# Gated cross-attention block on eight cores: stacked high and low values, a new order of steps 1 and 2, another refinement of the last root

## Chip, cores and metric
One Trainium2 chip, all 8 NeuronCores. Each core works on its own 4 of 32 sequences (256 tokens of width 512) with the same program; nothing is exchanged. The metric is the device time of the slowest core in microseconds.

## What is computed
```python
x = x + tanh(g_xattn) * attention(layernorm(x), ctx, ctx, pos, mask, Wq, Wk, Wv, Wo)
x = x + tanh(g_ffn) * (layernorm(x) @ w)          # w: int8 kernel, 64 rows repeated 8 times
# attention: 32 query heads, 8 key/value heads, D = 128, 64 tokens per sequence
q = rope(q @ Wq); k = rope(k @ Wk); v = v @ Wv
p = softmax(where(mask == 0, -1e9, q @ k.T / sqrt(D)))
return (p @ v) @ Wo
# layernorm: (x - mean) / sqrt(var + 1e-5)
```

## The kernel before
The work of a core is laid out in steps g = 0 to 7, one per key/value head (with its 4 query heads), behind a start that loads, turns and normalises the inputs. Nearly every product is made in three passes: each operand a is split into `a_hi` (ScalarE copies it into a rounded format, `high...`) and `a_lo` (VectorE or POOL subtracts, `low...`), and `passes` (lines 553 to 558) multiplies lo x hi, hi x lo, hi x hi. The order on each engine is written out by hand; semaphores join the engines, and an engine that waits holds back all that stands behind it.

One step g, as TensorE runs it (lines 737 to 746): `turn_probs(g-1)` transposes the probabilities into bank `turned_b`, which is also the second bank of the query projection; `scores(g)` (16 small matmuls, waits for POOL's `sum_q`); `project_q(g+1, 0)` and `(g+1, 1)` (24 matmuls of 256 columns each); in steps 1 and 3 a key unit; `result(g-2, t)` (2 x 12 matmuls of 512 columns); `attend(g-1)`, the product of probabilities and values. Between them:
- `scores(g)` -> VectorE `mask_scores`, `negate_maxima` -> ScalarE `exponentials` (8 pieces) -> VectorE `normalise` -> `turn_probs(g)`.
- `project_q(g+1, p)` -> ScalarE `swap_q` (halves of the head swapped) -> POOL `sin_q`, VectorE `cos_q` -> POOL `sum_q` -> `scores(g+1)`. ScalarE's `swap_q(g+1, 0)` stands behind `exponentials(g)`, and `high("Q", g+2, 1)` between the two swaps.
- `turn_probs(g-1)` -> ScalarE `empty_turned` (`p_hi`) -> VectorE `low_probs` (`p_lo`), which stands ahead of `mask_scores(g)` -> `attend(g-1)` -> ScalarE `high_o` -> VectorE `low_o` -> `result`.
- Weights come by DMA from SP into four stage slots in the order of `LOADS`; a slot is free when its `low` is done. POOL makes one half of the low parts of Wo (`low_first_results`), VectorE the other (`low_second_results`).

`attend` (lines 653 to 669): the 128 rows of a tile are two sequences of 64 tokens. Each of 3 passes has two matmuls over 64 rows, one per sequence, into two banks.

After `attend(1)`, PE continues with step 2; in step 1 TensorE does `turn_probs(0)`, `scores(1)`, both `project_q(2, ...)`, the key unit 6 and `attend(0)`, with no `result`.

The tail (from line 762): the result is added to x, its mean and variance are taken, the 512 columns are folded to 128, and a last matmul with the folded int8 weights (`ffn_hi`, `ffn_lo`) is scaled by 1/sqrt(var + eps) and the gate. The root comes from ScalarE; `last_roots` (lines 807 to 815) refines its inverse by one Newton step.

## Time and profile before
| what | value |
|---|---|
| median of 3 runs | 171.9 us (170.61 to 183.64) |
| profiled execution | 171.27 us, its slowest core's span 169.5 us |
| spans of the 8 cores | 167.4 to 169.5 us |
| TensorE busy (matmuls) | 155.8 us, 92% |
| VectorE, ScalarE, POOL busy | 67%, 65%, 54% |
| DMA | 23.19 MB, mean 137 GB/s |

Busy shares are means over the span. In the 40 slices of the page TensorE is at nine tenths or more from the 4th to the 13th, at 3 and 6 tenths in the 14th and 15th, and full from there to the last two; the granted clock is at 5 tenths in the 15th and 16th. A matmul's end is modelled, so the step from one start to the next is its price, not its duration.

### The profile page before, as it was taken

The numbers are of one execution on the slowest core, as the hardware profiler recorded it, in microseconds if no ns is written. First come the engines' busy times: TensorE is split into PE (matmuls) and PEld (weight loads), VectorE is DVE, ScalarE is ACT, GpSimd is POOL, SyncE is SP. The second block draws the span as 40 slices with busy tenths as digits, with TensorE's granted clock in tenths as the row PEclk, the third lists the DMA queues.
The fourth block names the chain that finished last, engine by engine and source line by source line (L and its number), as shares of the span: only waits on it lengthen the run. The fifth ranks groups of instructions, "written<-read, shape, count | busy, mean of one in ns | idle before, by whom it ended". The sixth has DMA issues, their size and how long they took to land.

```text
span 169.5 us, 2851 instructions; the slowest of 8 cores (167.4 to 169.5 us)
## 1 busy us (share of the span) xinstructions
PE 155.8 (92%) x1052; PEld 139.9 (83%) x1052; DVE 113.3 (67%) x158; ACT 110.1 (65%) x260; POOL 91.6 (54%) x63
## 2 busy tenths in 40 slices
PE   6569999999999369999999999999999999999990
PEld 6568799998999269988998899799879979777880
DVE  0338996975997687479956595765655447368294
ACT  3242999889929974794299469658944935993010
POOL 1600049979911996299019973980992498214030
PEclk9987999999999955899999999999999999999998
DMA  5799998677219350727841606437070000000003
GB/s 128 175 254 371 299 336 220 186 228 195 79 33 289 92 209 0 248 37 246 271 195 23 230 0 248 116 135 247 0 248 4 0 0 0 2 4 0 0 2 124
DMA packets 5150, 23.19 MB, mean 137 GB/s; under 512 B 848, under 2 KB 1360, under 8 KB 2960
## 3 DMA queue, kind: packets, MB, share of 16 engines
q1 hardware_dynamic: 4752, 22.61, 42.8%
q0 software_dynamic: 96, 0.26, 0.4%
q8 instruction: 8, 0.13, 0.3%
q10 hardware_dynamic: 288, 0.13, 0.3%
q14 instruction: 6, 0.05, 0.1%
HBM read 22.48 MB, written 0.52 MB: 136 GB/s over the span
## 4 chain that ended last, share of the span: by engine, by line
PE 67%; DVE 12%; ACT 10%; DMA 4%; issue 3%; POOL 1%; SPq 0%; DVEq 0%; POOLq 0%; ACTq 0%
PE bank L556 19%; PE bank L558 18%; PE bank L557 18%; PE bank L637 7%; ACT probs L447 4%; DMA stage<-in_wk 4%; PE bank L667 3%; DVE wq_lo L844 2%; ACT wo_hi L384 2%; DVE wo_lo L876 2%; PE bank L649 1%; DVE o_lo L908 1%; ACT o_hi L384 1%; DVE soft L897 1%; DVE p_lo L859 1%
## 5 line engine op out<-in xcount | busy, mean ns | idle before, releaser
L328 POOL TENSOR_TENSOR q_swap<-q_swap,sin_q_t 128x512 f32<-128x512 f32 x16 | 22.1, 1382 | 34.3 <-ACT q_swap L384 34.3
L556 PE MATMUL bank<-xt_hi,wq_lo 128*128 128x256 f32 x128 | 37.6, 294 | 0.0
L558 PE MATMUL bank<-xt_hi,wq_hi 128*128 128x256 f32 x128 | 36.8, 288 | 0.0
L557 PE MATMUL bank<-xt_lo,wq_hi 128*128 128x256 f32 x128 | 36.8, 287 | 0.0
L447 ACT ACTIVATE probs<-probs,soft 128x64 f32<-128x64 f32 x64 | 21.4, 335 | 16.0 <-DVE soft L897 16.0
L342 POOL TENSOR_TENSOR q_rot<-q_rot,q_swap 128x512 f32<-128x512 f32 x16 | 28.2, 1764 | 1.3
L556 PE MATMUL bank<-wo_hi,o_lo 128*128 128x512 f32 (+1 forms) x68 | 26.5, 389 | 0.1
L557 PE MATMUL bank<-wo_lo,o_hi 128*128 128x512 f32 (+1 forms) x68 | 26.0, 383 | 0.0
L558 PE MATMUL bank<-wo_hi,o_hi 128*128 128x512 f32 (+1 forms) x68 | 26.0, 382 | 0.0
L556 PEld LDWEIGHTS bank<-xt_hi,wq_lo 128*128 128x128 f32 x128 | 25.3, 198 | 0.0
L557 PEld LDWEIGHTS bank<-xt_lo,wq_hi 128*128 128x128 f32 x128 | 25.2, 197 | 0.0
L558 PEld LDWEIGHTS bank<-xt_hi,wq_hi 128*128 128x128 f32 x128 | 25.2, 197 | 0.0
L348 POOL TENSOR_TENSOR wo_lo<-stage,wo_hi 128x1024 fp32r<-128x1024 f32 x8 | 19.5, 2436 | 7.4 <-ACT wo_hi L384 7.4
L844 DVE TENSOR_TENSOR wq_lo<-stage,wq_hi 128x1024 fp32r<-128x1024 f32 x16 | 22.1, 1378 | 1.7 <-ACT wq_hi L384 1.7
L384 ACT ACTIVATE q_swap<-bank 64x512 f32<-64x512 f32 x32 | 19.0, 593 | 3.8 <-PE bank L558 1.8
L876 DVE TENSOR_TENSOR wo_lo<-stage,wo_hi 128x1024 fp32r<-128x1024 f32 x8 | 15.6, 1946 | 7.6 <-ACT wo_hi L384 7.6
L637 PE MATMUL bank<-k_rot,q_rot 128*128 128x64 f32 x128 | 17.2, 292 | 2.4 <-POOL q_rot L342 2.4
L637 PEld LDWEIGHTS bank<-k_rot,q_rot 128*128 128x128 f32 x128 | 16.5, 209 | 2.9 <-POOL q_rot L342 2.8
L384 ACT ACTIVATE o_hi<-bank 128x512 fp32r<-128x512 f32 x16 | 8.6, 591 | 13.5 <-PE bank L667 13.5
L384 ACT ACTIVATE wq_hi<-stage 128x1024 fp32r<-128x1024 f32 x16 | 16.9, 1062 | 0.1
L384 ACT ACTIVATE wo_hi<-stage 128x1024 fp32r<-128x1024 f32 x16 | 16.3, 1053 | 0.1
L556 PEld LDWEIGHTS bank<-wo_hi,o_lo 128*128 128x128 f32 x68 | 12.8, 188 | 3.1 <-DVE o_lo L908 0.5
(123 smaller groups left out, 303.1 us busy)
## 6 DMA issues: line engine op xcount, KB each, us to landing
stage<-in_wq SPq DMA_DIRECT2D x8, 1024.0 KB, 7.1
stage<-in_wo SPq DMA_DIRECT2D x8, 1024.0 KB, 5.7
...
```

What stands on the lines that cost most here:

```text
L328: nc.gpsimd.tensor_tensor(sw, sw, across(sin_q_t, 2), ALU.mult).then_inc(q_sin_ok, 1)
L342: nc.gpsimd.tensor_tensor(rotated(p), rotated(p), by_head(q_swap[:, p, :]), ALU.add).then_inc(q_ok, 1)
L348: nc.gpsimd.tensor_tensor(lo, raw, hi.bitcast(F32), ALU.subtract).then_inc(wo_lo_ok[0], 1)
L384: return nc.scalar.activation(to, what, ACT.Copy)
L447: ins = nc.scalar.activation(by_row()[:, n, :], by_row()[:, n, :], ACT.Exp, bias=soft[:, 0, n:n + 1], accum_out=soft[:, 1, n:n + 1])
L556: nc.tensor.matmul(to, a_lo, b_hi, start=start, stop=False)
L557: nc.tensor.matmul(to, a_hi, b_lo, start=False, stop=False)
L558: return nc.tensor.matmul(to, a_hi, b_hi, start=False, stop=stop)
L637: ins = nc.tensor.matmul(st_b[:, at:at + SEQ], q_rot[:, p, b], k_rot[:, (g // KU) % 2, g % KU, b * SEQ:(b + 1) * SEQ], start=True, stop=True)
L667: ins = nc.tensor.matmul(o_b[half][:, toks], v[own, u, t, cols], p[own, toks], start=first, stop=last)
L844: nc.vector.tensor_tensor(lo, raw, hi.bitcast(F32), ALU.subtract).then_inc(w_lo_ok[kind], 1)
L876: nc.vector.tensor_tensor(lo, raw, hi.bitcast(F32), ALU.subtract).then_inc(wo_lo_ok[1], 1)
```

## The change
- `v_hi`, `v_lo` become `v_both`: for each sequence (half) the 64 rows of its high values and, on the other 64 partitions, the low ones. `p_hi` holds the probabilities of one half on both sets of 64 partitions (POOL copies them across, `both_halves`), `p_lo` the low ones on its own 64 and zero on the others. So `attend` makes two passes over 128 rows instead of three over 64. `high_values`, `low_values`, `empty_turned`, `low_probs` each make two instructions over 64 partitions.
- `ffn_hi`, `ffn_lo` lie in `wv_hi`, `wv_lo`, which are free later than the own tensors were, so the FFN's centred weights are made after value unit 5; the gate is multiplied in there.
- Steps 1 and 2 are ordered anew on all engines; `project_q(3, 0)` stands ahead of `turn_probs(1)`.
- The last root r is refined as r + v/r (factor 2 in `centre`), with v from POOL and eps as ScalarE's bias; the table load for the root stands behind `high_o(7)`.

```diff
+VALUES_LOW = [(0, 0), (0, 1), (1, 1), (1, 0)]
-        v_hi, v_lo = (sb(n, [P, KV // VU, TILES, VU * D], F32R) for n in ("v_hi", "v_lo"))
+        v_both = sb("v_both", [P, KV // VU, TILES, 2, VU * D], F32R)
-        p_hi, p_lo = (sb(n, [P, TILES * PAIRS * P], F32R) for n in ("p_hi", "p_lo"))
+        p_hi, p_lo = (sb(n, [P, TILES, 2, PAIRS * P], F32R) for n in ("p_hi", "p_lo"))
...
+            nc.gpsimd.memset(p_lo[:, :, :, :].bitcast(F32), 0.0).then_inc(p_zero, 1)
+            def both_halves(g):
+                pool.wait_ge(p_hi_ok, g + 1)
...
+                pool.wait_ge(wo_lo_ok[0], max(g, 1))
+                for half in range(2):
+                    nc.gpsimd.tensor_copy(p_hi[half_rows(1 - half), :, half, :],
+                                          p_hi[half_rows(half), :, half, :].bitcast(F32)).then_inc(p_twice_ok, 1)
+                    pool.wait_ge(p_twice_ok, 2 * g + half + 1)
...
             sum_k(1)
+            low_first_results(0)
             for g in range(1, KV):
+                both_halves(g - 1)
...
-                low_first_results(g - 1)
+                if g > 1:
+                    low_first_results(g - 1)
+            both_halves(KV - 1)
             low_first_results(KV - 1)
...
-                copy(p_hi[:, :], turned_b[:, :]).then_inc(p_hi_ok, 1)
+                for half in range(2):
+                    own = half_rows(half)
+                    ins = copy(p_hi[own, :, half, :], turned_view()[own])
+                ins.then_inc(p_hi_ok, 1)
...
             exponentials(0)
-            act.wait_ge(ffn_done, 1)
-            copy(ffn_hi[:, :], o_b[0][:, :]).then_inc(ffn_hi_ok, 1)
...
                 if g == 1:
                     high_keys(2)
+                    high("Q", 3, 0)
+                    act.wait_ge(gate_ok, 1)
+                    act.wait_ge(ffn_done, 1)
+                    nc.scalar.activation(ffn_hi[:, :], o_b[0][:, :], ACT.Copy, scale=gates[:, 3:4]).then_inc(ffn_hi_ok, 1)
+                    high("O", 0, 0)
...
                 swap_q(g + 1, 0)
+                if g == 1:
+                    swap_q(g + 1, 1)
...
-            nc.scalar.activation(warm_out[:, :], warm[:, :], ACT.Sqrt)
             empty_turned(KV - 1)
...
             high_o(KV - 1)
+            nc.scalar.activation(warm_out[:, :], warm[:, :], ACT.Sqrt)
...
+                pe.wait_ge(p_twice_ok, 2 * (g + 1))
                 for t in range(TILES):
                     toks = slice(t * w, (t + 1) * w)
-                    for v, p, first, last in ((v_lo, p_hi, True, False), (v_hi, p_lo, False, False),
-                                              (v_hi, p_hi, False, True)):
-                        for half in range(2):
-                            own = half_rows(half)
-                            ins = nc.tensor.matmul(o_b[half][:, toks], v[own, u, t, cols], p[own, toks],
-                                                   start=first, stop=last)
+                    for half in range(2):
+                        for p in (p_lo, p_hi):
+                            ins = nc.tensor.matmul(o_b[half][:, toks], v_both[:, u, t, half, cols], p[:, t, half, :],
+                                                   start=p is p_lo, stop=p is p_hi)
...
             attend(0)
+
+            project_q(3, 0)
             for g in range(2, KV - 1):
                 turn_probs(g - 1)
                 scores(g)
-                project_q(g + 1, 0)
+                if g > 2:
+                    project_q(g + 1, 0)
...
                 chain(f_link, nc.vector.reciprocal(inv, root))
-                chain(f_link, nc.vector.tensor_tensor(a, inv, inv, ALU.mult))
-                chain(f_link, nc.vector.tensor_tensor(b, a, var, ALU.mult))
-                chain(f_link, nc.vector.tensor_scalar(a, b, -0.5, 1.5, ALU.mult, ALU.add))
-                chain(f_link, nc.vector.scalar_tensor_tensor(inv, inv, gates[:, 3:4], a, ALU.mult, ALU.mult))
+                dve.wait_ge(last_var, TILES)
+                chain(f_link, nc.vector.tensor_tensor(ratio, var, inv, ALU.mult))
+                chain(f_link, nc.vector.tensor_tensor(both, ratio, root, ALU.add))
+                chain(f_link, nc.vector.reciprocal(inv, both))
...
             normalise(0)
+            low("Q", 2, 0)
+            low("Q", 2, 1)
+            low_probs(0)
+            mask_scores(1)
+            negate_maxima(1)
+            low_values(1, 1)
+            low_keys(2)
+            low_values(1, 0)
 
             dve.wait_ge(ffn_hi_ok, 1)
...
+            low("Q", 3, 0)
             for g in range(1, KV):
...
                 if g == 1:
-                    low_keys(2)
-                if g + 2 < KV:
-                    low("Q", g + 2, 0)
+                    cos_q(2, 0)
+                    cos_q(2, 1)
                 normalise(g)
...
-            dve.wait_ge(f_link, 5)
-            variance(0, TILES)
             low_fold(1)
```

## Rows read from the trace of the kernel before
**Rows 1.** TensorE's waits: engine line, waited for, us in total, times, longest
```profile
PE bank L637 <- POOL q_rot L342: 2.4, 1, 2.4
PE bank L649 <- DVE q_rot L885: 1.9, 1, 1.9
```
**Rows 2.** Stretches of core 4: from:to, us, each engine's busy time, PEclk, DMA, GB/s
```profile
55.70:60.60 4.90, 0.69 (x6) 0.42 (x4) 3.13 (x4) 4.83 (x8) 4.74 (x5) 0.85 0.44 130
60.60:69.50 8.90, 8.87 (x42) 8.87 (x43) 6.91 (x9) 4.47 (x19) 5.80 (x3) 0.51 0.28 95
```
**Rows 3.** The same view of core 1
```profile
60.30:66.80 6.50, 6.47 (x30) 6.47 (x31) 5.57 (x7) 3.01 (x11) 5.79 (x3) 0.51 0.06 24
12.00:15.00 3.00, 1.20 (x5) 1.03 (x6) 2.21 (x3) 0.49 (x1) 0.00 (x0) 1.00 1.05 407
```
**Rows 4.** TensorE's timeline (start us, us, line, tiles), scores of steps 2 to 5
```profile
60.63 3.68 PE L637 MATMUL bank<-k_rot,q_rot 128*128 128x64 f32 x16 [2.38 <-POOL q_rot L342]
...
79.30 1.90 PE L637 MATMUL bank<-k_rot,q_rot 128*128 128x64 f32 x16
...
96.69 1.90 PE L637 MATMUL bank<-k_rot,q_rot 128*128 128x64 f32 x16
...
111.36 2.00 PE L637 MATMUL bank<-k_rot,q_rot 128*128 128x64 f32 x16
```
**Rows 5.** Timelines of VectorE and POOL in step 4
```profile
98.14 0.68 DVE L859 TENSOR_TENSOR p_lo<-bank,p_hi 128x512 fp32r<-128x512 f32 x1
98.74 0.68 DVE L891 TENSOR_TENSOR probs<-bank,cap 128x512 f32<-128x512 f32 x1
...
109.17 2.15 POOL L342 TENSOR_TENSOR q_rot<-q_rot,q_swap 128x512 f32<-128x512 f32 x1
```
**Rows 6.** Timelines of VectorE and POOL where both read SBUF twice
```profile
149.02 1.22 DVE L876 TENSOR_TENSOR wo_lo<-stage,wo_hi 128x1024 fp32r<-128x1024 f32 x1
...
152.78 2.58 DVE L876 TENSOR_TENSOR wo_lo<-stage,wo_hi 128x1024 fp32r<-128x1024 f32 x1 [1.20 <-ACT wo_hi L384]
...
151.88 2.40 POOL L348 TENSOR_TENSOR wo_lo<-stage,wo_hi 128x1024 fp32r<-128x1024 f32 x1 [6.58 <-ACT wo_hi L384]
...
55.48 1.40 DVE L844 TENSOR_TENSOR wq_lo<-stage,wq_hi 128x1024 fp32r<-128x1024 f32 x1 [0.34 <-ACT wq_hi L384]
...
55.88 2.13 POOL L342 TENSOR_TENSOR q_rot<-q_rot,q_swap 128x512 f32<-128x512 f32 x1
```
**Rows 7.** TensorE's timeline around one attention product, and two 256-column passes
```profile
138.98 0.39 PE L558 MATMUL bank<-wo_hi,o_hi 128*128 128x512 f32 x1
139.30 0.39 PE L667 MATMUL bank<-p_hi,v_lo 64*128 64x256 f32 x2
...
140.20 0.66 PE L649 MATMUL bank<-ident,probs 128*128 128x128 f32 x4
...
162.10 0.28 PE L557 MATMUL bank<-wo_lo,o_hi 128*128 128x256 f32 x1
162.22 0.28 PE L558 MATMUL bank<-wo_hi,o_hi 128*128 128x256 f32 x1
```
**Rows 8.** Groups by line and shape: busy us, mean ns, idle before
```profile
L384 ACT ACTIVATE q_swap<-bank 64x512 f32<-64x512 f32 x32 | 19.0, 593 | 3.8 <-PE bank L558 1.8 <-POOL q_rot L342 1.3
...
L384 ACT ACTIVATE p_hi<-bank 128x512 fp32r<-128x512 f32 x8 | 4.8, 600 | 0.0
...
L328 POOL TENSOR_TENSOR q_swap<-q_swap,sin_q_t 128x512 f32<-128x512 f32 x16 | 22.1, 1382 | 34.3 <-ACT q_swap L384 34.3
...
L293 POOL MEMSET ident<- 128x128 f32 x1 | 0.2, 204 | 0.0
```
**Rows 9.** VectorE's timeline in step 1
```profile
48.35 0.68 DVE L859 TENSOR_TENSOR p_lo<-bank,p_hi 128x512 fp32r<-128x512 f32 x1
...
54.45 0.69 DVE L885 TENSOR_TENSOR q_rot<-bank,cos_q_t 128x512 f32<-128x512 f32 x1 [0.35 <-ACT q_swap L384]
```
**Rows 10.** VectorE's timeline in the tail
```profile
163.97 0.17 DVE L795 TENSOR_SCALAR norm<-mean_var 128x2 f32<-128x2 f32 x1
```

More of the change, by code:

```diff
@@ L122, in build @@
         ffn_i = k_rot[:, 1, 0, 0:E // 4].bitcast(I32)
-        ffn_f = p_hi[:, :]
+        ffn_f = p_hi[:, 0].rearrange("p a n -> p (a n)")
         centre = sb("centre", [P, P], F32R)
-        ffn_hi, ffn_lo = (sb(n, [P, E], F32R) for n in ("ffn_hi", "ffn_lo"))
+        ffn_hi, ffn_lo = wv_hi[:, 0, :], wv_lo[:, 0, :]
         fold_hi, fold_lo = (xt_hi[:, n, :].rearrange("p (t n) -> p t n", t=TILES) for n in range(2))
@@ L292, in _ @@
             nc.gpsimd.memset(warm[:, :], 0.0).then_inc(warm_ok, 1)
+            nc.gpsimd.memset(eps[:, :], EPS).then_inc(eps_ok, 1)
             nc.gpsimd.memset(ident[:, :], 0.0).then_inc(ident_ok, 1)
@@ L441, in high_values @@
                 act.wait_ge(v_done, TILES * u + t + 1)
-                copy(v_hi[:, u, t, :], v_from(u, t)[:, :]).then_inc(v_hi_ok, 1)
+                for half in range(2):
+                    own = half_rows(half)
+                    ins = copy(v_both[own, u, t, half, :], v_from(u, t)[own, :])
+                ins.then_inc(v_hi_ok, 1)
             def exponentials(g):
@@ L453, in empty_turned @@
                 need(act, pv_done, g)
-                copy(p_hi[:, :], turned_b[:, :]).then_inc(p_hi_ok, 1)
+                for half in range(2):
+                    own = half_rows(half)
+                    ins = copy(p_hi[own, :, half, :], turned_view()[own])
+                ins.then_inc(p_hi_ok, 1)
             def high_o(g):
@@ L489, in _ @@
             act.wait_ge(ffn_in, 16)
[L490 removed]
+            copy(ffn_f, ffn_i[:, :].bitcast(I8)).then_inc(ffn_f_ok, 1)
             high_keys(1)
@@ L543, in high_fold, with last_sqrt @@
                 copy(fold_hi[:, t, :], fold_b[t][:, 0:P]).then_inc(f_hi, 1)
-            for t in range(TILES):
-                high_fold(t)
-            roots(0, TILES, 2)
+            def last_sqrt(t, link):
+                act.wait_ge(f_link, link)
+                nc.scalar.activation(norm[:, 1, t:t + 1], mean_var[:, t, 1:2], ACT.Sqrt, bias=eps[:, :]).then_inc(root_ok, 1)
+            act.wait_ge(eps_ok, 1)
+            high_fold(0)
+            last_sqrt(0, 2)
+            high_fold(1)
+            last_sqrt(1, 5)
             act.wait_ge(f_out, 2)
@@ L964, in _ @@
             normalise(0)
-            dve.wait_ge(ffn_hi_ok, 1)
-            nc.vector.tensor_tensor(ffn_lo[:, :], o_b[0][:, :], ffn_hi[:, :].bitcast(F32),
-                                    ALU.subtract).then_inc(ffn_lo_ok, 1)
-            low_values(1, 0)
-            low("Q", 2, 0)
-            low_values(1, 1)
-            low("Q", 2, 1)
+            low("Q", 2, 0)
[6 more added lines that the diff above has]
+            low_values(1, 0)
+            dve.wait_ge(ffn_hi_ok, 1)
+            dve.wait_ge(gate_ok, 1)
+            nc.vector.scalar_tensor_tensor(ffn_lo[:, :], o_b[0][:, :], gates[:, 3:4], ffn_hi[:, :].bitcast(F32),
+                                           ALU.mult, ALU.subtract).then_inc(ffn_lo_ok, 1)
+            low("Q", 3, 0)
             for g in range(1, KV):
@@ L975, in _ @@
                     low_o(g - 2)
-                low_probs(g - 1)
-                mask_scores(g)
-                negate_maxima(g)
+                    low_probs(g - 1)
+                    mask_scores(g)
+                    negate_maxima(g)
+                    if g + 2 < KV:
+                        low("Q", g + 2, 0)
                 if g == 1:
-                    low_keys(2)
-                if g + 2 < KV:
-                    low("Q", g + 2, 0)
+                    cos_q(2, 0)
+                    cos_q(2, 1)
                 normalise(g)
-                if g + 1 < KV:
+                if 1 < g and g + 1 < KV:
                     cos_q(g + 1, 0)
@@ L987, in _ @@
                     low("Q", g + 2, 1)
-                if g + 1 < KV:
+                if 1 < g and g + 1 < KV:
                     cos_q(g + 1, 1)
```

58 lines of the change are left out of this document (41 added, 17 removed).

## Prediction

> **What bounds the kernel now.** Read the granted clock and span of the cores first, then the page's 40 slices, then TensorE's waits, then the timelines of single engines around each wait. All numbers are core 4's, the slowest (169.5 us), unless another core is named. TensorE is busy nearly throughout. It loses time at one place in the middle: after the attention product of step 0 it waits 1.9 us for `cos_q` (the turned probabilities share a bank with the projection) and 2.4 us for POOL's rotated queries [rows 1]. In that gap it works 0.69 of 4.90 us, and then runs 8.9 us at a mean clock of 0.51, so at 1.2 GHz and not 2.4: 8.9 x 0.49 = 4.4 us lost [rows 2]. Core 1 lost 6.5 x 0.49 = 3.2 us there [rows 3]. So the place costs 4.3 us of waiting and 3.2 to 4.4 us of slow clock.
>
> The second thing to see is what the scores wait for from step to step. Call S2, S3... the starts of `scores(2)`, `scores(3)`...: 60.63, 79.30, 96.69, 111.36 [rows 4]. POOL's last rotation for step 5 runs from 109.17 for 2.15 us, to 111.32 [rows 5], and S5 is 111.36. Step 4's work on TensorE takes just as long, so the chain scores, mask, maxima, exponentials, swaps, cosine, rotation has no slack there. It runs 111.36 - 98.74 = 12.6 us from `mask_scores` to the next scores. The mask itself stands behind `low_probs` on VectorE (98.14, then 98.74) [rows 5].
>
> The third: a VectorE instruction with two SBUF inputs and a POOL instruction don't run at once; who began first goes on. `low_second_results` takes 1.22 us alone, but 2.58 us when it begins at 152.78 under POOL's 151.88 + 2.40 = 154.28: it ends 1.08 us after POOL does [rows 6]. The other way round, POOL's rotation at 55.88 takes 2.13 us instead of about 1.3, since `low` began at 55.48 and ended at 56.88 [rows 6]. `mask_scores`, `cos_q`, `low_probs`, `low_values` read PSUM and are not held up (0.6 to 0.7 us).
>
> **The attention product itself.** It was 12 matmuls over 64 rows in 6 pairs that run together; it becomes 8 over 128 rows. A 512-column pass began at 138.98 and takes 2 x 0.117 us, so the product has the time from 139.21 to the next transposes at 140.20: 0.99 us [rows 7]. One 256-column pass over 128 rows costs 0.117 (162.10, 162.22) [rows 7], eight cost 0.94. Gain 0.05 each; it counts only in steps that TensorE sets (3, 6, 7): 0.15 us. In the rows about 0.09 us are lost at each change between 64 and 128 rows (139.21 to 139.30). The Trainium skill, "TensorEngine Tiling (Array Packing)", Key Properties, says that changing the tiling mode drains the engine. By that rule alone, two changes fewer in each of eight products would give 8 x 0.18 = 1.4 us; the rows have two passes more (0.23 us) to set against it, and I go by the rows.
>
> **What stacking costs elsewhere.** `empty_turned`, `low_probs`, `high_values` and `low_values` each become two instructions over 64 partitions. ScalarE's swaps over 64 partitions take 0.59 us, its copies over 128 take 0.60 [rows 8]: half the partitions save nothing, so each split adds about 0.6 us on ScalarE and 0.6 on VectorE. POOL gets two copies of 64x512 per step. No such copy is in the trace: between 0.20 (a memset a quarter as long) and 1.38 us (two inputs, 128x512) [rows 8]. I take 0.6, nearer to one input. The Trainium skill, "GPSIMD Engine Reference", section 3.1, gives 1.03 cycles at 1.2 GHz per element for short bodies: 0.44 us each as an estimate, which would take 0.3 us off the tail and nothing elsewhere. In steps 3 to 6 POOL does them where it idles before the swaps, so they cost nothing; at 1.38 us each the last product would wait 0.9 us.
>
> **Steps 4 to 6.** Mask now waits for a longer `empty_turned` (+0.5) and `low_probs` (+0.6), of which the earlier wait for `low_o` hides little: +0.95 us on a chain without slack. In step 4 TensorE waits that long. In step 5 it doesn't: S5 came late, so products and `low_probs` lie earlier relative to the scores. Step 6 has 0.9 us slack. So +0.95 us once.
>
> **The new order of steps 1 and 2.** Moved: `project_q(3,0)` (24 passes, 2.8 us) into the gap; on ScalarE `high(Q,3,0)`, the FFN copy and `high(O,0,0)` ahead of the exponentials; `low_first_results(0)` and `both_halves(0)` ahead of POOL's rotations; on VectorE two split `low_values` (2.4), `low_keys` (1.2), `ffn_lo` (0.75) and `low(Q,3,0)` (1.1) ahead of `cos_q(2,0)`. SP's DMAs keep their order, but each waits for the `low` that frees its stage slot: O1's, behind `low(Q,3,1)`, is free at 62.3 in the schedule below, and first used at about 75, so no transfer is late. Forward from the trace, with rows 6 applied:
> - VectorE: `low_probs(0)` at 48.5 as before (48.35 [rows 9]), two parts to 49.7; maxima to 51.05; exponentials 51.1 to 53.9 on ScalarE; `low_values(1,1)` to 52.2; `low_keys(2)`, twice behind POOL (`low_first_results(0)` 50.3 to 52.7, first copy), to 54.3; `low_values(1,0)` to 55.5; `ffn_lo` to 56.2; `low(Q,3,0)`, briefly behind POOL, to 57.4; `cos_q(2,0)` to 58.05. Before, it began at 54.45 [rows 9].
> - POOL then: rotations of pair 0 to 59.35, then alternately with `normalise(1)` and `low(Q,3,1)`: pair 1 ends at 63.6. S2 = 63.7, 3.1 us later than before, with 2.8 us of projection already done. TensorE still idles 0.6, 0.65, 0.95 and 2.4 us.
> - VectorE: `low(Q,3,1)` to 62.3, `cos_k(2)`, `low_second_results(0)` behind POOL to 64.7, `low_o(0)` to 65.9, `low_probs(1)` to 67.1. Mask at 67.1. From there the 12.6 us of step 4, less 0.4 us as the keys and not the larger results contend: S3 = 79.3, what it was.
> - TensorE's work in step 2 is now only 1.75 + 2.8 + 5.6 + 0.94 + 0.5 = 11.6 us, so it is through at 75.3 and waits 4 us for S3.
>
> So the stall isn't removed but is late by a step: q(3,0) fills the gap before S2 and leaves one before S3, as the scores follow the chain and not TensorE. The clock fell in the gap of rows 2, 4.9 us with only the transposes in it; the gap ahead of S3 is nearly as long and as empty, so I expect it to fall again, now in step 3, where TensorE has 17.4 us of work and sets the pace. The loss is that of rows 2 and 3: 3.2 to 4.4 us (3.2 taken), on top of an S3 that held the old loss already.
>
> **Smaller ones.** The variance step and one of five chained tiny operations go: `variance` begins at 163.97, but the root waited also for `high_fold(1)`; the chain gains 0.25 us [rows 10]. The table load behind `high_o(7)` frees 0.5 us, which the split copy takes. At the end `low_first_results(7)` starts after the copies, and VectorE's `low_second_results(7)` behind it: +0.4. Tail +0.15. Two early splits delay the second values chunk by 0.1. FFN gate folded into `ffn_hi`: under other work.
>
> **Sum.** S3 0, clock +3.2, step 4 +0.95, products -0.15, tail and start +0.2: +4.2 us on the profiled execution of 171.27 us (span 169.5 and 1.8 around it) = 175.4 us. The median of the runs is 171.9; the profiled one is 0.4% below it.
>
> **Rivals.**
> - A, the forecast: S3 as before, clock falls in step 3: 175.4, own range 173 to 178 (4.4 for the clock, copies at 1.38: +2.1). Chance 0.50.
> - B: the clock doesn't fall in step 3, or falls already around S2, where chain and not TensorE sets the pace and the slow passes vanish in the 4 us wait. Then 175.4 - 3.2 = 172.2. For it: core 1 worked 1.20 of 3.00 us and stayed at 2.4 GHz [rows 3]. Against: all cores fell in the gap of rows 2. Chance 0.22.
> - C: VectorE and POOL don't meet so unluckily. With no holding up at all `cos_q(2,0)` begins 0.9 us earlier, S2 is 61.0, mask 63.8, S3 75.9, and the wait of 3.4 us drops no clock: -3.4 + 0.95 + 0.05 = -2.4: 168.9. Chance 0.14.
> - D, the other side: the gap shrinks by the whole 2.8 us of `project_q(3,0)`, the clock stays up, and S3 has no stall: 171.27 - 2.8 - 4.4 + 0.9 = 165.0. It decides if the mask starts 2 us behind S2 and the way from it to the next scores is at most 9.5 us instead of 12.2. Against: that way is exponentials 2.8, two swaps and a copy 3.4, mask and maxima 1.4, rotation 2.6 at the least, 10.2 together. Chance 0.14.
>
> A change is measurable here from about 2%, 3.4 us. Over it lie most of A (0.42), D and a little of C (0.18 faster); B, the rest of A and C are within (0.40). Leaving out D and A's last us gives 167.5 to 177.8.
>
> **What would show it.** S2 near 63.7 and S3 near 79.3 with TensorE waiting 3 to 4 us for POOL's `q_rot` before S3; 0.5 clock behind S3; `cos_q(2,0)` behind 57 us; S4 to S5 at 15.6 us; copies on POOL of about 0.6 us; products of 0.94 us. S3 before 76 us, or no wait ahead of it, breaks the forecast; so does a VectorE `low` that runs at full speed beside POOL.

## The result and the profile after

| what | before | after |
|---|---|---|
| median of 5 runs each | 171.9 us | 177.85 us (177.28 to 184.85) |
| ratio | | 1.035, interval 1.028 to 1.042: slower |
| slowest core's span, profiled | 169.5 us | 175.6 us |
| TensorE busy | 155.8 us, 92% | 157.2 us, 90% |
| VectorE, ScalarE, POOL busy | 67%, 65%, 54% | 72%, 68%, 60% |
| share of TensorE in the chain that ended last | 67% | 29% |

The ratio and every comparison below leave out runs in which the cores of one die showed a lower clock; without them the two medians are 171.4 and 177.4 us. The slowest core after is core 3; core 1 shows the common course. Its TensorE timeline (start us, us, line, tiles, idle before and releaser) shows the starts of `scores(2)`, `scores(3)` and `scores(5)`, called S2, S3 and S5 as in the prediction, to be read beside [rows 4], and the second matmul group that waits in step 2, `project_q(3, 1)`:

```profile
63.43 2.00 PE L688 MATMUL bank<-k_rot,q_rot 128*128 128x64 f32 x16 [1.77 <-POOL q_rot L352]
67.11 0.55 PE L607 MATMUL bank<-xt_hi,wq_lo 128*128 128x256 f32 x1 [1.68 <-DVE p_lo L920]
...
79.46 1.90 PE L688 MATMUL bank<-k_rot,q_rot 128*128 128x64 f32 x16
...
114.06 2.00 PE L688 MATMUL bank<-k_rot,q_rot 128*128 128x64 f32 x16 [1.35 <-POOL q_rot L352]
```

Stretches of core 1, from:to, us, busy time of TensorE, its weight loads, VectorE, ScalarE and POOL, granted clock, DMA share, GB/s; they answer [rows 2, 3]:

```profile
63.40:79.40 16.00, 14.29 (x76) 13.09 (x77) 12.82 (x15) 9.91 (x27) 11.44 (x9) 0.79 0.60 189
65.70:72.60 6.90, 5.49 (x25) 5.52 (x26) 4.86 (x8) 4.12 (x19) 2.57 (x4) 0.51 0.77 223
79.40:98.10 18.70, 17.47 (x127) 16.20 (x125) 14.49 (x16) 12.55 (x31) 11.48 (x8) 1.00 0.53 175
98.10:114.00 15.90, 14.62 (x102) 13.28 (x100) 11.50 (x15) 12.81 (x32) 13.67 (x10) 1.00 0.37 127
```

Read these first: the clock is at its lower level (1.2 GHz) from 65.7 to 72.6, and at full speed in step 3. It fell 2.3 us behind the wait of 1.8 us ahead of S2 and at the start of the wait of 1.7 us, which ended at 67.11. S3 comes at 79.46 with no wait ahead of it. Step 3 takes 18.7 us and step 4 15.9, where TensorE's own work was 17.4 and 14.7 [rows 4]. TensorE's waits on core 1 (us in total, times, longest), beside [rows 1]:

```profile
PE bank L688 <- POOL q_rot L352: 3.4, 3, 1.8
PE bank L607 <- DVE p_lo L920: 3.4, 3, 1.7
PE bank L607 <- POOL wo_lo L372: 0.4, 1, 0.4
```

The wait for `p_lo` is new. `project_q(g+1, 1)` writes the bank that holds the turned probabilities, so it waits until `low_probs(g-1)` has read them. In step 2 the projection that used to stand between the two has moved away, and `low_probs` is now two instructions. The move alone, with the old product, gives a wait of up to 0.97 us there (e2, e4). Groups by line and shape (busy us, mean ns), beside [rows 8]:

```profile
L364 POOL CAST p_hi<-p_hi 64x512 fp32r<-64x512 f32 x16 | 12.0, 750 | 6.9 <-ACT p_hi L416 5.6 <-POOL wo_lo L372 0.2
L920 DVE TENSOR_TENSOR p_lo<-bank,p_hi 64x512 fp32r<-64x512 f32 x16 | 11.0, 686 | 1.9 <-ACT p_hi L416 1.8
L416 ACT ACTIVATE p_hi<-bank 64x512 fp32r<-64x512 f32 x16 | 9.4, 590 | 2.5 <-PE bank L700 2.4
```

On these two engines half the partitions cost what all do: 686 ns against 0.68 us on VectorE [rows 5], 590 against 600 on ScalarE.

Step 3, VectorE's timeline, then POOL's (core 1). `mask_scores(3)` is at 85.33, 5.9 us behind S3, with hardly a gap on VectorE from 76.26 on. The last line is from step 1 of the kernel before (core 4):

```profile
76.26 3.25 DVE L898 TENSOR_TENSOR wk_lo<-stage,wk_hi 128x512 fp32r<-128x512 f32 x2 [0.81 <-ACT wk_hi L416]
79.42 3.37 DVE L939 TENSOR_TENSOR wo_lo<-stage,wo_hi 128x1024 fp32r<-128x1024 f32 x1
82.72 1.27 DVE L971 TENSOR_TENSOR o_lo<-bank,o_hi 128x512 fp32r<-128x512 f32 x2
83.92 1.38 DVE L920 TENSOR_TENSOR p_lo<-bank,p_hi 64x512 fp32r<-64x512 f32 x2
85.33 0.69 DVE L954 TENSOR_TENSOR probs<-bank,cap 128x512 f32<-128x512 f32 x1
...
77.34 1.61 POOL L352 TENSOR_TENSOR q_rot<-q_rot,q_swap 128x512 f32<-128x512 f32 x1
78.91 2.81 POOL L372 TENSOR_TENSOR wo_lo<-stage,wo_hi 128x1024 fp32r<-128x1024 f32 x1
...
50.26 1.28 DVE L844 TENSOR_TENSOR wk_lo<-stage,wk_hi 128x512 fp32r<-128x512 f32 x2
```

`low_keys(3)` takes 3.25 us where the pair took 1.28 in step 1 of before, `low_second_results(1)` 3.37 where one costs 1.22 [rows 6]. Both stand beside POOL instructions (77.34 and 78.91 on); the second ends 1.07 us behind POOL's 81.72, as in rows 6. The Trainium skill, "SBUF — State Buffer", Terms, says of the port pair that VectorE and GpSimd share that the loser "**fully blocks**". This trace agrees with that rule.

The tail of core 1, POOL and VectorE:

```profile
154.58 1.28 POOL L364 CAST p_hi<-p_hi 64x512 fp32r<-64x512 f32 x2 [4.78 <-ACT p_hi L416]
155.94 2.40 POOL L372 TENSOR_TENSOR wo_lo<-stage,wo_hi 128x1024 fp32r<-128x1024 f32 x1
...
154.55 1.39 DVE L920 TENSOR_TENSOR p_lo<-bank,p_hi 64x512 fp32r<-64x512 f32 x2 [0.46 <-ACT p_hi L416]
156.58 2.84 DVE L939 TENSOR_TENSOR wo_lo<-stage,wo_hi 128x1024 fp32r<-128x1024 f32 x1 [0.64 <-ACT wo_hi L416]
159.45 1.29 DVE L971 TENSOR_TENSOR o_lo<-bank,o_hi 128x512 fp32r<-128x512 f32 x2
```

### The profile page after: what moved, and what is told of

It is laid out like the page before. It is cut to its first block, busy times and chain, and to the rows that moved or that the text cites. A ratio compares the mean times of both kernels' runs of the same rounds, so it can differ in the third digit from the quotient of the medians.

```text
span 175.6 us, 2852 instructions; the slowest of 8 cores (173.3 to 175.6 us)
## 1 busy us (share of the span) xinstructions
PE 157.2 (90%) x1020; PEld 142.1 (81%) x1020; DVE 125.7 (72%) x168; ACT 119.0 (68%) x273; POOL 105.4 (60%) x83
## 4 chain that ended last, share of the span: by engine, by line
PE 29%; DVE 22%; ACT 17%; issue 13%; DMA 8%; POOL 6%; SPq 3%; DVEq 0%; ACTq 0%; POOLq 0%
PE bank L607 8%; DMA stage<-in_wq 8%; PE bank L608 8%; PE bank L609 8%; ACT probs L482 7%; DVE wq_lo L898 4%; ACT q_swap L416 3%; DVE p_lo L920 3%; POOL q_rot L352 3%; DVE wo_lo L939 2%; PE bank L688 2%; DVE o_lo L971 2%; POOL q_swap L338 2%; DVE wk_lo L898 2%; ACT wo_hi L416 2%
## 5 line engine op out<-in xcount | busy, mean ns | idle before, releaser
L607 PE MATMUL bank<-xt_hi,wq_lo 128*128 128x256 f32 x128 | 38.4, 300 | 4.0 <-DVE p_lo L920 2.9
L482 ACT ACTIVATE probs<-probs,soft 128x64 f32<-128x64 f32 x64 | 21.5, 336 | 18.6 <-DVE soft L960 18.5
L352 POOL TENSOR_TENSOR q_rot<-q_rot,q_swap 128x512 f32<-128x512 f32 x16 | 29.1, 1821 | 3.4 <-DVE q_rot L948 2.2
L608 PEld LDWEIGHTS bank<-xt_lo,wq_hi 128*128 128x128 f32 x128 | 25.7, 201 | 0.0
L898 DVE TENSOR_TENSOR wq_lo<-stage,wq_hi 128x1024 fp32r<-128x1024 f32 x16 | 24.2, 1515 | 1.9 <-ACT wq_hi L416 1.9
L688 PE MATMUL bank<-k_rot,q_rot 128*128 128x64 f32 x128 | 16.7, 286 | 3.6 <-POOL q_rot L352 3.6
L688 PEld LDWEIGHTS bank<-k_rot,q_rot 128*128 128x128 f32 x128 | 15.9, 202 | 4.6 <-POOL q_rot L352 4.6
L416 ACT ACTIVATE q_swap<-bank 64x512 f32<-64x512 f32 x32 | 18.9, 591 | 0.9 <-PE bank L609 0.5
L364 POOL CAST p_hi<-p_hi 64x512 fp32r<-64x512 f32 x16 | 12.0, 750 | 6.9 <-ACT p_hi L416 5.6
```

The lines of the kernel that those rows point to most:

```text
L352: nc.gpsimd.tensor_tensor(rotated(p), rotated(p), by_head(q_swap[:, p, :]), ALU.add).then_inc(q_ok, 1)
L364: nc.gpsimd.tensor_copy(p_hi[half_rows(1 - half), :, half, :], p_hi[half_rows(half), :, half, :].bitcast(F32)).then_inc(p_twice_ok, 1)
L416: return nc.scalar.activation(to, what, ACT.Copy)
L482: ins = nc.scalar.activation(by_row()[:, n, :], by_row()[:, n, :], ACT.Exp, bias=soft[:, 0, n:n + 1], accum_out=soft[:, 1, n:n + 1])
L607: nc.tensor.matmul(to, a_lo, b_hi, start=start, stop=False)
L608: nc.tensor.matmul(to, a_hi, b_lo, start=False, stop=False)
```

## The account by steps

The same events are in every kernel: the starts of the scores (S1 to S7), of `turn_probs(7)` (T7), of the first `add_result` (R) and the end. Each column is the difference of two of them, read from the timelines, the median over a run's cores (six of them in e3). The last column is good to about 0.05 us. Shown are all kernels, so that each experiment below can point at its row.

| kernel | S1 | S1-S2 | S2-S3 | S3-S4 | S4-S5 | S5-S6 | S6-S7 | S7-T7 | T7-R | R-end |
|---|---|---|---|---|---|---|---|---|---|---|
| before | 44.1 | 16.10 | 17.68 | 17.39 | 14.69 | 14.69 | 14.64 | 8.50 | 10.59 | 9.72 |
| after | 44.1 | 19.36 | 16.02 | 18.68 | 15.91 | 14.58 | 14.97 | 9.05 | 11.67 | 9.43 |
| e1 root | 43.6 | 16.28 | 18.02 | 17.31 | 14.69 | 14.69 | 14.60 | 8.50 | 10.25 | 9.64 |
| e2 hoist | 43.9 | 16.12 | 15.09 | 18.25 | 14.69 | 14.69 | 14.66 | 8.50 | 10.61 | 9.72 |
| e3 stack | 43.6 | 19.21 | 17.53 | 17.54 | 15.90 | 14.57 | 15.03 | 9.06 | 12.19 | 9.67 |
| e4 order, root | 43.9 | 16.83 | 15.01 | 18.53 | 14.70 | 14.69 | 14.60 | 8.50 | 10.24 | 9.74 |
| e5 | 44.1 | 19.30 | 14.72 | 18.44 | 15.06 | 14.58 | 14.51 | 8.66 | 11.20 | 9.42 |
| e6 | 44.5 | 19.34 | 15.67 | 19.04 | 15.91 | 15.32 | 15.02 | 9.06 | 11.49 | 9.43 |
| e7 | 44.4 | 19.30 | 14.49 | 17.31 | 15.51 | 14.72 | 14.53 | 8.98 | 11.67 | 9.41 |
| e8 | 43.9 | 16.34 | 14.17 | 17.41 | 14.58 | 14.69 | 14.62 | 8.50 | 10.22 | 9.67 |
| e9 | 43.6 | 19.09 | 15.69 | 19.04 | 15.91 | 16.05 | 15.03 | 9.05 | 11.28 | 9.46 |
| e10 | 43.8 | 19.08 | 15.56 | 19.15 | 15.91 | 15.33 | 15.01 | 9.05 | 11.69 | 9.43 |
| e11 | 43.7 | 17.06 | 15.47 | 18.43 | 14.85 | 14.72 | 14.51 | 8.41 | 10.22 | 9.43 |
| e12 | 43.8 | 16.34 | 14.18 | 17.31 | 14.59 | 14.68 | 14.51 | 8.41 | 10.18 | 9.65 |
| e13 | 44.2 | 19.09 | 15.70 | 19.15 | 15.67 | 14.71 | 14.61 | 9.06 | 11.05 | 9.50 |
| e14 | 43.8 | 18.75 | 15.07 | 18.32 | 15.08 | 14.58 | 14.50 | 8.69 | 10.98 | 9.55 |

## Experiments, first round: the parts of the change alone

The theory after the result: the stacking's added vector instructions cost the time, by way of VectorE's queue; the slow clock is a by-product without a price. The rival: the new order and the slow clock cost it.

**e1_root.** The kernel before with the change's root alone.
```diff
-            roots(0, TILES, 2)
+            nc.gpsimd.tensor_scalar(norm[:, 0, 0:1], mean_var[:, 0, 1:2], EPS, None, ALU.add)   # and tile 1
+            last_sqrt(0, 2)   # and (1, 5); table load behind high_o(7)
+                chain(f_link, nc.vector.tensor_tensor(ratio, var, inv, ALU.mult))
```


> The kernel before with the last root as r + v/r, the gate in the FFN matrix, the centre doubled and the table load behind high_o(7); order and product as before. Theory (the chain was read rightly): the way from the first add_result to the last add_ffn shortens by 0.25 us from 5.7 us, the rest stays: ratio 0.997 to 1.000. Rival (the tail's loss of 1.3 us in the changed kernel comes from the root and the moved table load, not from the stacked product): 0.5 to 1 us slower than before, ratio 1.003 to 1.006, and turn(7) to end 20.7 us instead of 20.3.

169.94 and 170.24 us beside 170.55 and 171.18 before. The gain is 0.4 us in the steps' sum of the tail (T7-R 0.34, R-end 0.08). The shorter chain lies in R-end, where the theory had 0.25 us and 0.08 came. Of this edit only the moved table load lies in T7-R, so it is the likely source of the 0.34. The rival falls.

**e2_hoist.** One line of TensorE's order moved in the kernel before.
```diff
             attend(0)
+            project_q(3, 0)
             for g in range(2, KV - 1):
                 turn_probs(g - 1)
                 scores(g)
-                project_q(g + 1, 0)
+                if g > 2:
+                    project_q(g + 1, 0)
```


> The kernel before with one thing moved: TensorE's project_q(3,0) stands ahead of turn_probs(1). S2 is then set by the same chain as before and starts at 60.6 us (the wait before it 2.8 us shorter). Theory: project_q(3,0) isn't on the scores' chain; from S2 the chain needs about 15 us to S3, so S3 is at 75.5 to 76.5 us instead of 79.3, with TensorE waiting for it 0 to 3 us: ratio 0.98 to 0.985 if the clock stays up, 0.995 to 1.0 if it falls in step 3 instead of step 2. Rival (S3 is set by a chain that begins before S2 and TensorE's work never mattered): S3 stays at 79.3 and the ratio is 1.0 whatever the clock does.

Ratio 0.989 (0.983 to 0.995), 169.15 us. S2 to S3 shrinks by 2.6 us, as the theory says; the rival falls. But step 3 gives 0.9 us back, which the theory didn't have, and the ratio is above its 0.98 to 0.985. Timelines of TensorE, first core 0, whose clock stayed up, then core 4, whose clock was at 0.50 from 62.2 to 69.0:

```profile
59.24 2.00 PE L637 MATMUL bank<-k_rot,q_rot 128*128 128x64 f32 x16 [1.19 <-POOL q_rot L342]
74.07 2.00 PE L637 MATMUL bank<-k_rot,q_rot 128*128 128x64 f32 x16 [1.46 <-POOL q_rot L342]
92.65 1.90 PE L637 MATMUL bank<-k_rot,q_rot 128*128 128x64 f32 x16
...
60.64 2.25 PE L637 MATMUL bank<-k_rot,q_rot 128*128 128x64 f32 x16 [1.25 <-POOL q_rot L342]
76.05 1.90 PE L637 MATMUL bank<-k_rot,q_rot 128*128 128x64 f32 x16
94.07 1.90 PE L637 MATMUL bank<-k_rot,q_rot 128*128 128x64 f32 x16
```

S2 to S4 is 92.65 - 59.24 = 33.41 us on the one and 94.07 - 60.64 = 33.43 on the other. On all eight cores it lies between 33.2 and 33.5, on the four whose stretch of slow clock was 6.8 us long as on the four that had none. So something else than TensorE's rate sets S4 here, and the loss is hidden. The stacked kernels show the same: in e10 the slow stretch was 3.4 us long on two cores and 6.8 on six, and S2 to S4 is 34.7 to 34.8 us on all eight.

**e3_stack.** The product stacked in the kernel before (its order, its root; the FFN's matrix is made behind the last value unit, as it lies in the values' space).
```diff
+                pe.wait_ge(p_twice_ok, 2 * (g + 1))
-                    for v, p, first, last in ((v_lo, p_hi, True, False), (v_hi, p_lo, False, False),
-                                              (v_hi, p_hi, False, True)):
+                    for half in range(2):
+                        for p in (p_lo, p_hi):
...
+                both_halves(g - 1)   # and the four splits, as in the change
```


> The kernel before with its own order and its own root, but the product over 128 rows with stacked high and low values (copies split by halves, two copies on POOL a step); the FFN matrix lies in the values' space and is therefore made only behind the last values unit. Theory (the stacking costs nearly all): each step whose scores wait for low_probs grows by 0.5 to 1.3 us, the tail by 1 us: 4 to 6 us slower, ratio 1.023 to 1.035. Rival (the new order costs nearly all): under 2 us slower, ratio below 1.012.

177.45 us beside 170.55 and 171.18: 6.6 us more, above the theory's 4 to 6. The row has +3.1 in step 1 and +1.2 in step 4, as after.

**e4_order_root.** The changed kernel with the old product.
```diff
-                both_halves(g - 1)
-                for half in range(2):
-                    own = half_rows(half)
-                    ins = copy(p_hi[own, :, half, :], turned_view()[own])
+                copy(p_hi[:, :], turned_b[:, :]).then_inc(p_hi_ok, 1)
```


> The changed kernel with its new order of steps 1 and 2 and its root, but the product of before over 64 rows (no split copies, no copies on POOL). Theory (stacking costs all and the order gains a little): S2 near 61.5 us, S3 near 77, S4 to S5 14.7 as before: 169 to 171 us, ratio 0.985 to 0.995. Rival (the new order costs): S3 at 79 and the ratio 1.0 to 1.02.

169.67 and 170.2 us: about 1 us faster than before. S1 to S2 is only 0.7 us longer than before (16.83 against 16.10), S3 1.9 us earlier in the row. The theory holds, but for S3 to S4: 18.5 us here too, without any stacking, so most of the 1.3 us that step 3 lost comes with the new order, as in e2. S2 (60.7) and S3 (75.7) came 0.8 and 1.3 us earlier than forecast. Taken together the new order and the root still gain; the stacking costs the rest, e4 to after 7 us.

## Second round: what of the stacking costs, and what sets step 3

**e5_half_low_probs.**
```diff
                 if g == 0:
                     dve.wait_ge(p_zero, 1)
-                for half in range(2):
+                for half in range(1):   # in low_probs: half of p_lo stays zero
```


> The changed kernel with only the first of the two instructions of low_probs in every step (the low part of the second sequence's probabilities is left out and stays zero; the number of matmuls is the same). It takes 0.7 us off VectorE ahead of each mask and off each wait of project_q(g+1,1) for p_lo. Theory (the split of low_probs is on the chain in steps 1, 2 or 3, and 4): S1 to S2, S2 to S4 and S4 to S5 shorten by 0.6 to 0.7 each (19.3, 34.7, 15.9 us now), 2 us in all, ratio 1.021 to 1.026. Rival (ScalarE's split empty_turned and POOL's copies carry the loss, low_probs is covered by other waits): under 0.7 us in all, ratio 1.031 or more.

Ratio 1.012 (1.005 to 1.019) against after's 1.035: 4 us less, twice the theory's 2. The rival falls. The theory misses in step 1 (0.06 us freed), holds in step 4 (0.85 for 0.6 to 0.7), and is too small in step 2 and silent on step 6 and the tail (1.3, 0.5, and 0.9 with S7-T7). With this edit the slow stretch in steps 1 and 2 is 3.4 us long on every core and not 6.8.

**e6_small_copies.**
```diff
+                    few = slice(0, PAIRS * P if g == 0 else 4)
-                    nc.gpsimd.tensor_copy(p_hi[half_rows(1 - half), :, half, :],
+                    nc.gpsimd.tensor_copy(p_hi[half_rows(1 - half), :, half, few],
```


> The changed kernel with POOL's two copies of 64x512 cut to 64x4 a piece in all steps but the first (the rest of the copied high probabilities is left out; same number of instructions). Theory (POOL's copies matter only at the end, where low_first_results(7) and through it low_second_results(7) stand behind them): turn(7) to the first add_result 10.7 us instead of 11.7, everything before it within 0.3 us, ratio 1.028 to 1.03. Rival (VectorE's two-input instructions are held up behind the copies in every step): S2 to S4 shortens by over 1 us as well, ratio below 1.025.

Ratio 1.037 (1.030 to 1.043). Both miss: the tail gains 0.2 us, the rest nothing. `low_first_results(7)` waits for ScalarE's `wo_hi` then, not for the copies. So POOL's copies behind the first product's pair are worth 0.2 us by themselves, all in the tail; the first pair, which e6 leaves whole, is tried in e10.

**e7_probs_first.**
```diff
+                    if g == KV - 1:
+                        low_o(g - 2)
-                    low_o(g - 2)
                     low_probs(g - 1)
                     mask_scores(g)
                     negate_maxima(g)
+                    if g < KV - 1:
+                        low_o(g - 2)
+                    if g == 3:
+                        low_second_results(1)   # was at the end of step 2
...
+                if 1 < g < KV - 1:              # ScalarE: high_o(g - 2) now behind empty_turned(g - 1)
+                    high_o(g - 2)
```


> The changed kernel with another order of what exists: ScalarE's empty_turned(g-1) ahead of high_o(g-2), VectorE's low_probs(g-1), mask and maxima ahead of low_o(g-2), and low_second_results(1) behind the maxima of step 3. Theory (S3, S4 and S5 are set by VectorE's queue ahead of the mask, not by TensorE and its clock): mask(3) comes 2 us behind S3 instead of 5.9, S3 to S4 falls from 18.6 to about 17.5 and S4 to S5 from 15.9 to 14.8, S2 to S3 by about 1 us: 3 us in all, 174.5 to 175, ratio 1.012 to 1.02. Rival (TensorE at half its rate around S2 sets S3 and S4): S2 to S4 stays at 34.7, ratio 1.028 or more.

Ratio 1.016 (1.009 to 1.023), 173.87 us. S3 to S4 falls to TensorE's own 17.3, S2 to S3 by 1.5 us, S4 to S5 by only 0.4 where 1.1 was expected. The rival falls: S2 to S4 is 31.8 us, not 34.7. VectorE's timeline of step 3, core 4, where S3 is at 78.25:

```profile
75.52 3.23 DVE L900 TENSOR_TENSOR wk_lo<-stage,wk_hi 128x512 fp32r<-128x512 f32 x2 [0.79 <-ACT wk_hi L416]
78.67 1.38 DVE L922 TENSOR_TENSOR p_lo<-bank,p_hi 64x512 fp32r<-64x512 f32 x2
80.29 0.69 DVE L956 TENSOR_TENSOR probs<-bank,cap 128x512 f32<-128x512 f32 x1 [0.23 <-PE bank L690]
```

The mask is 2.0 us behind S3, and waits for the scores and not for its engine. `low_keys(3)` still takes 3.23 us ahead of it; what moved is `low_o(1)` and `low_second_results(1)`. In step 4 the mask is still 2.9 us behind S4 (95.57; 2.1 before, 3.4 after):

```profile
95.77 1.20 ACT L416 ACTIVATE p_hi<-bank 64x512 fp32r<-64x512 f32 x2 [3.79 <-PE bank L702]
96.99 1.39 DVE L922 TENSOR_TENSOR p_lo<-bank,p_hi 64x512 fp32r<-64x512 f32 x2 [3.75 <-ACT p_hi L416]
98.42 0.69 DVE L956 TENSOR_TENSOR probs<-bank,cap 128x512 f32<-128x512 f32 x1
```

The two split instructions stand one behind the other between the transposes and the mask, and this reordering doesn't take them away: that is the 0.8 us by which step 4 stays longer than before. With the queue out of the way the slow clock does get a price: S2 to S4 is 31.8 us on the six cores with a slow stretch of 3.4 us or none, and 32.3 and 32.9 on the two where it was 6.8.

**e8_hoist_root_first.** The kernel before with the edits of e1, e2 and e7.
```diff
+            project_q(3, 0)          # e2
+                if 1 < g < KV - 1:   # e7's order
+                    low_o(g - 2)
+                if g == 3:
+                    low_second_results(1)
```


> The kernel before with the three things that cost nothing: project_q(3,0) ahead of turn_probs(1), the new root, and the order of e7 (probabilities and mask ahead of the attention results' split, low_second_results(1) behind the maxima of step 3); product over 64 rows. Theory: S3 is as in e2 (14.9 to 15.5 us behind S2), and S3 to S4 falls from e2's 18.6 to 17.4, TensorE's own work: 167.0 to 168.2 us, ratio 0.975 to 0.982. Rival (once VectorE's queue is out of the way the clock lost around S2 is no longer hidden): cores that fell lose 2 to 3 us against those that didn't, and the slowest core gives 169 us or more, ratio 0.99.

Ratio 0.979 (0.972 to 0.986), 166.86 us: faster than both kernels, as the theory said (its 167.0 to 168.2 was a little high). Five of the eight cores stayed at 2.4 GHz in all the middle. Three had a slow stretch of 3.4 us, which cost 0 to 0.3 us, so the rival's 2 to 3 us didn't come; a stretch of 6.8 us, as in e7, didn't occur here.

## Third round: the remainder

**e9_half_values**, **e10_first_copies.** Step 1's added work on VectorE and on POOL, one at a time. These two and e11, e13 and e14 also clear `p_hi` and `v_both` on POOL at the start, so that what they leave out is zero.
```diff
-                for half in range(2):
+                for half in range(2 if u == 0 else 1):          # e9, low_values
...
+                    few = slice(0, 4 if g == 0 else PAIRS * P)   # e10, both_halves
```


> The changed kernel with only the first of the two instructions of low_values for the second pair of heads' values (unit 1, two tiles, both in step 1; the low part of the second sequence's values there is left out). It takes 1.4 us off VectorE between the maxima of step 1 and cos_q(2,0). Theory (S2 is 2.5 us later than with the same order and an unsplit product because VectorE's queue ahead of cos_q(2,0) is longer): S1 to S2 falls from 19.3 to 18.0 to 18.6 us, less than 1.4 since low_keys(2) can't pass POOL's first copies. Rival (S2 waits for ScalarE's split copies and POOL's copies, not for VectorE): S1 to S2 stays at 19.3.

> The changed kernel with POOL's two copies of 64x512 in the first product cut to 64x4 a piece (the rest of the copied high probabilities of step 0 is left out). Theory (low_keys(2) is held up behind the copies, 52.07 to 54.09 us): S1 to S2 falls by 0.3 to 0.7 from 19.3 us, since the second low_keys runs 0.8 us earlier and POOL's first rotation no longer hangs on the copies. Rival (the copies cost nothing in step 1 either): S1 to S2 within 0.1 of 19.3.

176.65 us for e9; 177.1 us and ratio 1.037 (1.028 to 1.046) for e10. S1 to S2 falls by 0.27 and 0.28 us: e9's theory misses, e10's is just short of its 0.3. That is little of the 2.5 us between e4 and after. That two so different cuts free the same amount has a reason, shown at e13.

**e11_no_extras.** All four splits and the copies cut down at once.
```diff
-                for half in range(2):
+                for half in range(1):                            # in all four
+                    few = slice(0, 4)
```


> The changed kernel with every second instruction of the splits left out (low_values, high_values, low_probs, empty_turned: half of their results stay zero) and POOL's copies cut to 64x4 a piece in all steps; the product's eight matmuls, its waits and the order of the work stay. Theory (the change loses its time in the added vector instructions alone): the times between the scores are those of e4, 16.8, 15.0, 18.5, 14.7, 14.6 to 14.7, 14.5 us, tail 10.2, and the slowest core gives 169 to 170 us, ratio 0.985 to 0.995. Rival (part of the loss comes from the product itself, its weights or its waits): 171 us or more, with S5 to S6 and S6 to S7 above e4's.

168.85 and 168.98 us, beside 170.08 to 171.95 before. The row is e4's within 0.25 us in all columns but S2-S3 (+0.46) and R-end (-0.31). The rival falls: the 7 us between e4 and after are these instructions, and not the product over 128 rows.

**e12_product128.** The kernel of e8 with a product of eight matmuls over 128 rows from the operands that are there; it sums both sequences' rows, so its result isn't the attention's.
```diff
+                    for half in range(2):
+                        for v, p in ((v_lo, p_lo), (v_hi, p_hi)):
+                            ins = nc.tensor.matmul(o_b[half][:, toks], v[:, u, t, cols], p[:, toks],
```


> The kernel of e8 with its product over 128 rows in eight matmuls, from the operands that are there (both sequences' rows are summed in one pass, so the product isn't the attention's; no instruction is added elsewhere). It prices the product alone, in a kernel in which TensorE sets steps 3 to 7. Theory (by the rows 8 x 0.117 us against 0.99, and two fewer gaps): S5 to S6 falls from 14.69 to 14.58, 0.05 to 0.11 us in each of eight products, 0.3 to 0.6 us in all, ratio 0.974 to 0.978. Rival (each change between 64 and 128 rows drains TensorE and costs more than the gap in the rows shows): 1.2 to 1.6 us less than e8, ratio 0.97 or below, S5 to S6 at 14.5 or less.

Ratio 0.975 (0.967 to 0.982) against e8's 0.979; the median of spans 163.8 against 164.0. In three of the columns that TensorE sets the product gains 0.10 (S3-S4), 0.11 (S6-S7) and 0.09 us (S7-T7); S4-S5 and S5-S6, for which the theory had a gain, stay within 0.01. TensorE's timeline around one product, e8 (core 2):

```profile
119.19 0.39 PE L573 MATMUL bank<-wo_hi,o_hi 128*128 128x512 f32 x1
119.51 0.39 PE L682 MATMUL bank<-p_hi,v_lo 64*128 64x256 f32 x2
...
120.42 0.66 PE L664 MATMUL bank<-ident,probs 128*128 128x128 f32 x4
```

and e12 (core 2):

```profile
119.00 0.40 PE L573 MATMUL bank<-wo_hi,o_hi 128*128 128x512 f32 x1
119.23 0.28 PE L680 MATMUL bank<-p_lo,v_lo 128*128 128x256 f32 x1
...
120.19 0.60 PE L664 MATMUL bank<-ident,probs 128*128 128x128 f32 x4
```

The gap of 0.09 us ahead of the product (0.32 instead of 0.23) goes and the added passes take half of it back, which leaves 1.19 us for 1.23; the transposes behind, which no longer follow a 64-row product, take 0.60 for 0.66. The Trainium skill, "TensorEngine Tiling (Array Packing)", Key Properties, says that a change of mode drains the engine; the gap agrees with it. But two such gaps of the rows are 0.18 us a product, and 0.10 came.

**e13_half_scalar**, **e14_half_rest.** e11 in two complementary parts: ScalarE's splits (e13), VectorE's and POOL's (e14).
```diff
-                for half in range(2):
+                for half in range(1):   # e13: empty_turned, high_values; e14: low_probs, low_values, and few = slice(0, 4)
```


> The changed kernel with only the first of the two copies of every high_values and every empty_turned on ScalarE (half of the high parts stay zero); VectorE's splits and POOL's copies stay whole. e11 without any extras had S1 to S2 at 17.1 us and turn(7) to the first add_result at 10.2; the changed kernel has 19.3 and 11.7. Theory (ScalarE's splits push high(O,0,0) back, with it POOL's low_first_results(0), and with that VectorE's low_keys(2), which can't run beside it): S1 to S2 falls to 18.0 us or less, and the tail by 0.5 us, since high(O,7,0) stands behind the split. Rival (VectorE's own added instructions make the chain in step 1): S1 to S2 stays above 18.9.

> The complement of e13: ScalarE's splits stay whole, VectorE does only the first half of every low_values and low_probs, POOL's copies are cut to 64x4 a piece in all steps (the rest of these results is left out). Theory (one part alone doesn't free step 1, since the three engines hand the delay on to each other): S1 to S2 falls to about 18.3 us, so that the gains of e13 and e14 add up to e11's 2.3 us; S4 to S5 at 15.0 us as in e5, or below. Rival (VectorE's and POOL's parts are all of it): S1 to S2 at e11's 17.1.

174.72 and 172.18 us, beside 170.47 to 171.07 before. In step 1 e13 frees 0.27 us and e14 0.61, where both at once (e11) free 2.3. e13's theory (S1 to S2 at 18.0 or less) misses and its rival's number (above 18.9) comes, but e14 speaks against that rival's cause: with VectorE's and POOL's parts cut, S1 to S2 is still 18.75, above e14's theory (18.3) and far above its rival (17.1). Why the parts don't add up stands in the rows ahead of `cos_q(2, 0)`: `low("Q", 3, 0)` on VectorE and `sin_q(2, 0)` on POOL, first e13, then e11 (core 4 of both, S1 at 44.27 and 43.89):

```profile
55.76 1.60 DVE L902 TENSOR_TENSOR wq_lo<-stage,wq_hi 128x1024 fp32r<-128x1024 f32 x1
54.98 1.29 POOL L341 TENSOR_TENSOR q_swap<-q_swap,sin_q_t 128x512 f32<-128x512 f32 x1 [2.50 <-ACT q_swap L419]
...
53.24 1.22 DVE L903 TENSOR_TENSOR wq_lo<-stage,wq_hi 128x1024 fp32r<-128x1024 f32 x1
53.74 1.87 POOL L341 TENSOR_TENSOR q_swap<-q_swap,sin_q_t 128x512 f32<-128x512 f32 x1 [1.86 <-ACT q_swap L420]
```

In e13 `low` begins while POOL runs and ends 1.09 us behind it (57.36, POOL 56.27). So it is on all eight cores of e9, e13 and e14 and on seven of e10 (1.08 to 1.09 us): however much is cut ahead of it, `low` can't end sooner than that, and three different cuts give the same 19.1 us (in e14 `sin_q` itself begins 0.3 us earlier). Only when so much is cut that `low` begins before `sin_q` does it run in 1.22 us, and `cos_q` starts 2.5 us earlier; that is so on all cores of e11, and of e4. In T7-R the two nearly add up: 0.62 and 0.69, together 1.45.

## Why the prediction was wrong

The direction was right. 175.4 us were forecast and 177.85 came, just above the 177.8 at which the stated range ended. The largest term, though, never came, and others that were missing or too small stood in its place. By its own steps:

- **S2 near 63.7, `cos_q(2,0)` near 57, S3 near 79.3.** Measured on core 1: 63.43, 57.35, 79.46. The forward schedule with the blocking of [rows 6] held: the mask of step 2 is at 66.99 for 67.1, and POOL's last rotation for step 3 ends at 78.95. But the sign that was named with it, a wait of 3 to 4 us ahead of S3, is missing: TensorE came to S3 only at 79.46 itself. And "S3 = 79.3, what it was" compared with core 4, whose step 2 had cost 18.7 us; the other cores of before had S3 at 77.2 to 78.6. Against the median of the cores S3 is 1.6 us late (35.38 us behind S1, not 33.78). Core 4 had, with core 0, a slow stretch of 10.2 us, the others 6.8, and the change took this disadvantage away, not everybody's.
- **The clock falls in step 3, +3.2 us.** This step failed, and it carried the forecast. On all eight cores the clock fell between 63.3 and 66.7, around S2, and stayed up in step 3. The waits up to S2, the last of 1.8 us, were enough: on cores 3, 5 and 6 it fell before TensorE waited for `low_probs(1)`. At half its rate for 6.8 us, and with that second wait, TensorE filled step 2, so the 4 us wait ahead of S3 never came, and at S4 nothing was left to pay: that is rival B's mechanism. e2 (with and without the slow stretch) and e10 (3.4 and 6.8 us of it) show it by equal times from S2 to S4. The mechanism that was forecast does exist: on one core of e12 the clock was at 0.50 from 76.5 to 79.9, in step 3 behind a wait of 0.9 us ahead of S3, and its step 3 took 18.84 us instead of 17.32.
- **Step 3 unchanged at 17.4.** Missed, +1.3. The prediction let TensorE set step 3 and didn't follow VectorE's queue there. With S3 earlier, `low_keys(3)`, `low_second_results(1)`, both held up by POOL, and `low_o(1)` stand ahead of `low_probs(2)` and the mask. e7 moves the latter two behind the mask and takes the 1.3 us back. Most of it comes with the new order: e2 and e4 have 18.3 and 18.5 us there without stacking.
- **Step 4 +0.95.** Measured 1.22 (15.91 - 14.69), the term a bit too small; it is there in e3, gone in e4, and 0.85 of it in e5 hangs on `low_probs`.
- **Products -0.15.** 0.10 instead of 0.05 in three columns of e12, about -0.3.
- **POOL's copies of 0.6 us cost nothing in steps 3 to 6.** A pair takes 1.28 us alone; e6 confirms it. The estimate of 0.44 us for one copy, worked out from the Trainium skill, "GPSIMD Engine Reference", section 3.1, is below the row's 0.64.
- **Tail and start +0.2.** Mis-sized: S6 to the end grew by 1.67 us (0.33 + 0.55 + 1.08 - 0.29). The prediction had slack in step 6, where 0.33 us were lost. It gave the freed table load to `empty_turned(7)`, took +0.4 for POOL's half and VectorE's half of Wo behind the copies, and didn't count `low_probs(7)` ahead of the last product, nor that `high("O",7,0)` is late behind the split. `low_second_results(7)` took 2.84 us and held `low_o(7)` to 159.45. In T7-R, 1.08 us longer, e13 frees 0.62 and e14 0.69.
- **Root -0.25.** With the stacking -0.29 in R-end, alone -0.08, and -0.34 in T7-R, probably the table load.

The sum by columns: 3.26 - 1.66 + 1.29 + 1.22 - 0.11 + 0.33 + 0.55 + 1.08 - 0.29 = 5.7 us, of medians; the slowest core grew by 6.1. Wrong terms partly cancelled (3.2 us forecast that didn't come; 1.6 in S3, 1.3 in step 3 and 1.5 in the tail that weren't forecast), so that the number came within 2.5 us was in good part luck. Shown by runs is that the instructions added on ScalarE, VectorE and POOL cost 7 us (e4 and e11 against after) and that the new order with the new root gains about 1 (e4). A fixed share of each engine in step 1 doesn't exist, as its cost hangs on which of `low("Q", 3, 0)` and `sin_q(2, 0)` begins first.
